# Stacking keys and queries by on-chip DMAs, with rows of their own for the maxima, in a gated cross-attention and mixture-of-experts kernel

## The chip, the cores and the metric

One Trainium2 chip, all 8 cores, in one launch. The batch of 32 is cut into 8 times 4; every core runs the same program on its own four batch elements and there is no exchange between cores. The metric is the device time of the slowest core in microseconds (us).

## What is computed

For each batch element x and its context c are 64 channels by 256 positions. The first half is a cross-attention with 8 heads of 8 channels over the channels-first layout; the second is a feed-forward block of 8 experts with the two best experts of each row, in which a row is one channel of x and its 256 positions are the features.

```python
x = x + tanh(g_xattn[0]) * xattn(layernorm(x), ctx)
x = x + tanh(g_ffn[0]) * ffn(layernorm(x))

# xattn: q = Wq x + bq, k = Wk c + bk, v = Wv c + bv, rotary on q and k over positions
scores = einsum('bhtc,bhsc->bhts', q, k) / sqrt(8)
out = einsum('bhts,bhsc->bhtc', softmax(scores), v)      # then Wo out + bo
# ffn: w = softmax over the two largest of x Wg^T, spread to 8 experts
h = silu(x W1[e]^T) * (x W2[e]^T)                         # 176 hidden units, 8 experts
y = y + w[..., e:e+1] * (h W3[e]^T)
```

## The kernel before

A core's four batch elements are two pairs; a pair fills 128 partitions (2 times 64 channels). The 16 heads of a pair are cut into four groups of 4 heads (`GH`, `GPP`), so there are eight groups (`GROUPS`), numbered through both pairs. Each engine has one hand-written program, in order, and the engines meet by semaphores alone; what is written later on an engine, or on SP's DMA queue, waits for what is written earlier.

**Projection and rotation.** PE projects K, Q and V of each pair with block-diagonal weights (`project`, line 264). The rotary product of the first pair is made on DVE (`rotate`, lines 731 to 761), that of the second on GpSimd (`rotate(i)`, lines 969 to 982) from copies that ACT makes (`copy_rope`, line 569). Each rotated tensor is split into a rounded part `kq_hi` and a remainder `kq_lo`, so that fp32r products keep nearly full precision.

**Stacking.** A head has only 8 channels. For a group, four heads stand in four blocks of 32 partitions (`Q`), and each block holds three terms of 8 rows (high, low, high against high, high, low). PE makes this layout by selection matrices `sel_r` (`stack_k`, `stack_q`, lines 295 and 304) in PSUM; ACT copies the stacked Q to `qS` (`copy_q`, line 587), and copies each head's 24 rows of K into a tile `kM` in which all other rows are fixed (`mask_k`, line 593, four times a group). `kM` has three buffers. Rows 24 and 25 of each block are ones in `kM` and carry the negated row maximum, in two bf16 parts.

**Scores.** Per head PE makes the scores with positions of Q on partitions (`score`, line 316); DVE takes the maximum over keys (`row_max`, line 765), one head at a time; `split_max` (lines 776 and 779) makes the two bf16 parts in `mpl`; PE adds them transposed onto the stacked Q in PSUM (`add_max`, line 326); ACT copies the sum to `qM` (`copy_qm`, line 604). With it PE makes the transposed scores, from which the maximum is already taken (`score_t`, line 338), ACT takes the exponential (`expo`, line 610), and PE weighs V (`weigh`, line 352), with a column of ones in `vE` for the sum. DVE turns the result back, divides, and turns it again (`normalise`, lines 786 to 796), once a group. Order on PE, lines 488 to 526: a group's scores stand between the transposed scores of the group before and the weighing of the one before that.

**Output and feed-forward.** `project_out(p)` (line 361) gives a pair's attention output, DVE adds it to x and takes the second normalisation's moments (lines 801 to 808), GpSimd makes the inverse root (`inverse_root`, lines 965 and 967), DVE normalises (812), PE transposes (`turn_x2`, line 368), ACT and DVE split into high and low (615, 818). Then PE runs `up` (line 376), `turn_h` (413) and `down` (423) for both pairs, three products for each in fp32r.

**Weights.** The up weights come in eight loads, the down weights in four, of 352 KB each, through four raw buffers (`RAW`, lines 242 to 248). GpSimd splits each into high and low (`split_up`, `split_down`, lines 990, 992, 997 and 999). A load into a used buffer waits on SP for the split of the load four before it: `sp.wait_ge(up_split, 1 + i - RAW)`. GpSimd's order is: fills, the inverse roots of the first normalisation, the second pair's rotation, `residual` for both pairs (line 986), eight `split_up`, `split_down(0)`, the inverse root of the second normalisation for pair 0, `split_down` 1 and 2, the inverse root for pair 1, `split_down(3)`.

Of the kernel before, what the change touches and what calls it, by code (L numbers as in the profile page):

```python
# [17 lines left out]
F32 = mybir.dt.float32  # L18
# [16 lines left out]
GROUPS = PAIRS * GPP  # L35
Q = P // GH
# [11 lines left out]
MROW = 3 * KCH  # L48
KBUF = 3
# [5 lines left out]
C_SEL, C_ID = 0, 4 * P  # L55
# [27 lines left out]
def constants():  # L83
    out = np.zeros((P, C_ALL), np.float32)

    rows = ((0, 1), (2,), (0, 2), (1,))
    sel = np.zeros((GPP, GH, KCH, 4, P), np.float32)
    for kind in range(4):
        for j in range(GH):
            for r in rows[kind]:  # L90
                for c in range(KCH):
                    sel[:, j, c, kind, Q * j + r * KCH + c] = 1.0
    out[:, C_SEL:C_SEL + 4 * P] = sel.reshape(P, 4 * P)
    out[:, C_ID:C_ID + P] = np.eye(P, dtype=np.float32)
    out[:, C_IOTA:C_IOTA + E] = np.arange(E, dtype=np.float32)
    return out


def build(nc, x, ctx_in, w_proj, table_a, table_c, gates, w_o, w_up, w_down, out):
# [3 lines left out]
    with ExitStack() as stack:  # L103
# [6 lines left out]
        def sem(name):  # L110
# [4 lines left out]
        wp = sb("wp", [P, 5, P])  # L115
        wo = sb("wo", [P, 2, C + 1])
# [6 lines left out]
        sel_r = sb("sel_r", [P, 4, GPP, P], F32R)  # L123
        ident_b, zeros_b = sb("ident_b", [P, P], BF16), sb("zeros_b", [P, 512], BF16)
# [11 lines left out]
        kq_hi, kq_lo = (sb(n, [P, PAIRS, 2, T], F32R) for n in ("kq_hi", "kq_lo"))  # L136

        vE = sb("vE", [P, PAIRS, TC, 2 * HEADS, Q])
        qS = sb("qS", [P, KBUF, T], F32R)
        kM = sb("kM", [P, KBUF, GH, T], F32R)  # L140
        qM = sb("qM", [P, 2, T], F32R)
        negm = sb("negm", [P, 2, GH, TC])
        mpl = sb("mpl", [P, 2, TC, P], BF16)
        probs = sb("probs", [P, 2, GH, TC, T])
        oT = sb("oT", [P, 2, T])
        rden = sb("rden", [P, 2, T // Q, 1])
        att = sb("att", [P, PAIRS, GPP, T])
# [18 lines left out]
        s_bank = [bank("s_bank0"), bank("s_bank1")]  # L166
        st_bank = [bank("st_bank0"), bank("st_bank1")]
        stk_bank = [bank("stk_bank0"), bank("stk_bank1")]
        pv_bank, aux = bank("pv_bank"), bank("aux")

        u_bank, v_bank = [s_bank[0], stk_bank[0]], [s_bank[1], stk_bank[1]]
# [10 lines left out]
        pool_consts, v_ones, sel_zeroed, sel_ready = sem("pool_consts"), sem("v_ones"), sem("sel_zeroed"), sem("sel_ready")  # L182
        k_zeroed, k_ones, ident_ready, tanh_g, gates_ready = (
            sem("k_zeroed"), sem("k_ones"), sem("ident_ready"), sem("tanh_g"), sem("gates_ready"))
# [4 lines left out]
        rope = [sem("rope0"), sem("rope1")]  # L189
        k_rest = sem("k_rest")  # L190
        rope_copied, v_copied = sem("rope_copied"), sem("v_copied")
        k_stacked, q_stacked = sem("k_stacked"), sem("q_stacked")
        k_masked, q_copied = sem("k_masked"), sem("q_copied")

        scored, reduced, m_split, m_added = sem("scored"), sem("reduced"), sem("m_split"), sem("m_added")
# [16 lines left out]
        ROPE = 5  # L212

        def k_stack(n):

            return stk_bank[n % 2 if n else 1][:, T:2 * T]
# [14 lines left out]
        def _(sp):  # L231
            sp.dma_start(ct[:, 0, :], c_d[0]).then_inc(c_in[0], 16)
            sp.dma_start(wp[:, 0:2, :], w_proj[:, 0:2, :]).then_inc(wp_in[0], 16)
            sp.dma_start(xt[:, 0, :], x_d[0]).then_inc(x_in[0], 16)
            sp.dma_start(wp[:, 2:5, :], w_proj[:, 2:5, :]).then_inc(wp_in[1], 16)
            sp.dma_start(tab[:], table_a).then_inc(tab_in, 16)
            sp.dma_start(xt[:, 1, :], x_d[1]).then_inc(x_in[1], 16)
            sp.dma_start(ct[:, 1, :], c_d[1]).then_inc(c_in[1], 16)
# [3 lines left out]
            for i in range(UP_LOADS):  # L242
                if i >= RAW:
                    sp.wait_ge(up_split, 1 + i - RAW)
                sp.dma_start(load_raw(i), up_piece(w_up, i)).then_inc(up_in[i], 16)
            for i in range(DN_LOADS):
                sp.wait_ge(up_split, 1 + UP_LOADS + i - RAW)
                sp.dma_start(load_raw(UP_LOADS + i), dn_piece(w_down, i)).then_inc(dn_in[i], 16)
# [6 lines left out]
        def _(pe):  # L255
            def warm(n, to=s_bank[0]):

                for _ in range(n):
                    pe.matmul(to[:], zeros_b[:, 0:P], zeros_b[:], start=True, stop=True)

            def project(i, r, src, to, done):


                pe.matmul(to[:, r * T:(r + 1) * T], wp[:, 2 * i + r, :], src, start=True, stop=True).then_inc(done, 1)  # L264
# [10 lines left out]
            def project_v(p):  # L275
                for s in range(TC):
                    mm = pe.matmul(pv_bank[:, p * T + s * P:p * T + (s + 1) * P], ct[:, p, s * P:(s + 1) * P], wp[:, 4, :],
                                   start=True, stop=True)
                mm.then_inc(v_proj, 1)


            def stack_k(n):
                p, g = n // GPP, n % GPP
                if p == 0:
                    pe.wait_ge(k_rest, 1)
                else:
                    pe.wait_ge(rope[1], ROPE)
                if n < GPP:
                    pe.wait_ge(sel_ready, g + 1)
                if n == 1:  # L290
                    pe.wait_ge(k_masked, GH)
                if n >= 2:
                    pe.wait_ge(qm_copied, n - 1)
                for part, src in enumerate((kq_hi, kq_lo)):
# [13 lines left out]
            def score(n, h):  # L308

                pe.wait_ge(k_masked, 4 * n + h + 1)  # L310
                if h == 0:
                    pe.wait_ge(q_copied, n + 1)
# [777 lines left out]
```

## Time and profile before

| | |
|---|---|
| median of three runs | 94.37 us (93.05 to 94.63) |
| the profiled execution's own time | 93.05 us |
| its span, slowest core (core 5) | 90.4 us (cores 87.9 to 90.4) |
| mean granted clock of PE on that core | 0.960 |
| PE busy | 75.4 us, 83% of the span |
| DVE busy | 69.5 us, 77% |
| ACT busy | 51.7 us, 57% |
| GpSimd (POOL) busy | 46.1 us, 51% |
| DMA | 3463 packets, 6.20 MB |

The profile is one execution, taken on its slowest core. Times inside it run from the span's start. The engines are PE (matmul), PEld (weight load), DVE, ACT, POOL, and SP for the DMA queue; "L316" is line 316 of the kernel. The time of the execution holds 2.65 us that lie outside the span.

### The profile page before, as it was taken

The numbers are of one execution on the slowest core, as the hardware profiler recorded it, in microseconds if no ns is written. First come the engines' busy times: TensorE is split into PE (matmuls) and PEld (weight loads), VectorE is DVE, ScalarE is ACT, GpSimd is POOL, SyncE is SP. The second block draws the span as 40 slices with busy tenths as digits, with TensorE's granted clock in tenths as the row PEclk, the third lists the DMA queues.
The fourth block names the chain that finished last, engine by engine and source line by source line (L and its number), as shares of the span: only waits on it lengthen the run. The fifth ranks groups of instructions, "written<-read, shape, count | busy, mean of one in ns | idle before, by whom it ended". The sixth has DMA issues, their size and how long they took to land.

```text
span 90.4 us, 1668 instructions; the slowest of 8 cores (87.9 to 90.4 us)
## 1 busy us (share of the span) xinstructions
PE 75.4 (83%) x549; PEld 58.6 (65%) x549; DVE 69.5 (77%) x170; ACT 51.7 (57%) x115; POOL 46.1 (51%) x53
## 2 busy tenths in 40 slices
PE   4930599687959997969699799999999999999950
PEld 1510489564837774747476445769697999999940
DVE  5415988199898999999998887799998978578510
ACT  6590383878888997969689947713223242044200
POOL 7507348858999999999960007980029200000000
PEclk9997557999999999999999999999999999999999
DMA  2979991000006666455550000000000000001001
GB/s 45 130 202 271 301 287 76 0 0 0 0 0 167 150 102 157 130 140 140 154 160 0 0 0 0 7 0 0 0 0 0 7 0 0 0 0 58 4 0 58
DMA packets 3463, 6.20 MB, mean 69 GB/s; under 512 B 512, under 2 KB 1664, under 8 KB 3456
## 3 DMA queue, kind: packets, MB, share of 16 engines
q1 hardware_dynamic: 3456, 6.11, 26.4%
q8 instruction: 4, 0.07, 0.3%
q14 instruction: 3, 0.02, 0.1%
HBM read 5.85 MB, written 0.26 MB: 68 GB/s over the span
## 4 chain that ended last, share of the span: by engine, by line
PE 46%; DVE 30%; issue 7%; ACT 6%; DMA 5%; POOL 1%; SPq 1%; DVEq 0%; ACTq 0%; POOLq 0%
DVE negm L765 6%; DMA xt<-in_x_dram 5%; PE st_bank L338 5%; PE s_bank L316 5%; DVE mpl L779 5%; PE pv_bank L352 4%; PE aux L423 4%; PE pv_bank L423 4%; PE s_bank L376 4%; PE stk_bank L376 4%; DVE mpl L776 3%; PE st_bank L264 3%; ACT kM L593 2%; ACT probs L610 2%; PE st_bank L413 2%
## 5 line engine op out<-in xcount | busy, mean ns | idle before, releaser
L765 DVE TENSOR_REDUCE negm<-s_bank 128x2 f32<-128x512 f32 x32 | 21.5, 683 | 4.0 <-PE s_bank L316 3.5
L610 ACT ACTIVATE probs<-st_bank 128x512 f32<-128x512 f32 x32 | 18.4, 594 | 3.2 <-PE st_bank L338 2.9
L316 PE MATMUL s_bank<-kM,qS 128*128 128x256 f32 x64 | 13.7, 297 | 1.6 <-ACT qS L587 0.8
L338 PE MATMUL st_bank<-qM,kM 128*128 128x256 f32 x64 | 14.2, 309 | 0.7 <-ACT probs L610 0.6
L992 POOL TENSOR_TENSOR wup_lo<-w_raw,wup_hi 128x704 fp32r<-128x704 f32 (+1 forms) x8 | 13.7, 1713 | 0.7
L338 PEld LDWEIGHTS st_bank<-qM,kM 128*128 128x128 f32 x64 | 9.6, 188 | 6.4 <-issue 3.9
L593 ACT ACTIVATE kM<-stk_bank 24x256 fp32r<-24x256 f32 x32 | 11.9, 373 | 2.0 <-PE stk_bank L295 1.4
L316 PEld LDWEIGHTS s_bank<-kM,qS 128*128 128x128 f32 x64 | 9.6, 188 | 3.3 <-ACT kM L593 1.8
L965 POOL TENSOR_SCALAR veps<-mv 128x1 f32<-128x1 f32 x4 | 1.0, 242 | 19.1 <-DVE mv L808 14.3
L352 PE MATMUL pv_bank<-probs,vE 128*32 128x256 f32 x128 | 10.0, 390 | 0.0
L635 ACT ACTIVATE hT_hi<-st_bank 128x512 fp32r<-128x512 f32 (+1 forms) x6 | 3.4, 564 | 7.5 <-PE st_bank L413 7.5
L264 PE MATMUL st_bank<-xn,wp 128*128 128x256 f32 x8 | 3.2, 523 | 4.7 <-DVE xn L728 4.7
L999 POOL TENSOR_TENSOR wdn_lo<-w_raw,wdn_hi 128x704 fp32r<-128x704 f32 x4 | 6.9, 1716 | 0.3
L990 POOL TENSOR_SCALAR wup_hi<-w_raw 128x704 fp32r<-128x704 f32 (+1 forms) x8 | 6.3, 791 | 0.0
L264 PEld LDWEIGHTS st_bank<-xn,wp 128*128 128x128 f32 x8 | 1.8, 256 | 5.4 <-issue 5.2
L779 DVE TENSOR_TENSOR mpl<-negm,mpl 128x8 bf16<-128x8 f32 x8 | 5.1, 638 | 0.1
L326 PE MATMUL stk_bank<-ident_b,mpl 128*128 128x128 bf16 x16 | 2.3, 224 | 3.4 <-DVE mpl L779 3.4
L873 DVE TENSOR_TENSOR hT_lo<-st_bank,hT_hi 128x512 fp32r<-128x512 f32 (+1 forms) x6 | 3.8, 640 | 1.2 <-ACT hT_hi L635 1.2
L566 ACT ACTIVATE sel_r<-cst 32x512 fp32r<-32x512 f32 x4 | 2.5, 628 | 3.8 <-DMA cst<-in_table_c_dram 3.8
L604 ACT ACTIVATE qM<-stk_bank 128x256 fp32r<-128x256 f32 x8 | 3.1, 383 | 2.6 <-PE stk_bank L326 2.6
L628 ACT ACTIVATE rot_a<-s_bank 128x352 f32<-128x352 f32 x4 | 1.8, 460 | 4.4 <-PE s_bank L376 4.4
L376 PE MATMUL stk_bank<-wup_hi,xT_hi 128*128 128x352 f32 x16 | 4.2, 342 | 0.0
(123 smaller groups left out, 189.2 us busy)
## 6 DMA issues: line engine op xcount, KB each, us to landing
w_raw<-in_w_up_dram SPq DMA_DIRECT2D x6, 352.0 KB, 3.8
w_raw<-in_w_down_dram SPq DMA_DIRECT2D x4, 352.0 KB, 4.0
w_raw<-in_w_up_dram SPq DMA_DIRECT2D x2, 356.0 KB, 7.1
cst<-in_table_c_dram SPq DMA_DIRECT2D x1, 324.0 KB, 6.5
tab<-in_table_a_dram SPq DMA_DIRECT2D x1, 258.5 KB, 5.6
ct<-in_ctx_dram SPq DMA_DIRECT2D x2, 128.0 KB, 3.8
xt<-in_x_dram SPq DMA_DIRECT2D x2, 128.0 KB, 5.2
out_dram<-res SPq DMA_DIRECT2D x2, 128.0 KB, 2.0
```

Of the source, the lines that this page charges most:

```text
L264: pe.matmul(to[:, r * T:(r + 1) * T], wp[:, 2 * i + r, :], src, start=True, stop=True).then_inc(done, 1)
L316: mm = pe.matmul(s_bank[h % 2][:, t * T:(t + 1) * T], qS[:, n % KBUF, t * P:(t + 1) * P], kM[:, n % KBUF, h, :], start=True, stop=True)
L338: mm = pe.matmul(st_bank[h % 2][:, s * T:(s + 1) * T], kM[:, n % KBUF, h, s * P:(s + 1) * P], qM[:, n % 2, :], start=True, stop=True)
L352: mm = pe.matmul(pv_bank[Q * j:Q * j + Q, 0:T], vE[:, p, s, g * GH + j, :], probs[:, n % 2, j, s, :], start=(s == 0), stop=(s == TC - 1))
L376: mm = pe.matmul(to, a[i](k), b[j](k), start=(first and n == 0 and k == 0), stop=(last and n == 2 and k == KD - 1))
L423: mm = pe.matmul(y_bank[p][:, 0:T], a[:, j % HBUF, i * P:(i + 1) * P], w[:, b0 + i, :], start=(b0 + i == 0 and m == 0), stop=(b0 + i == FC ...
L593: nc.scalar.activation(kM[rows, n % KBUF, j, :], k_stack(n)[rows], ACT.Identity).then_inc(k_masked, 1)
L610: nc.scalar.activation(probs[:, n % 2, h, :, :].rearrange("p s t -> p (s t)"), st_bank[h % 2][:], ACT.Exp, scale=SCALE).then_inc(exp_done, 1)
L765: nc.vector.tensor_reduce(negm[:, n % 2, h, :], s_bank[h % 2][:].rearrange("p (t s) -> p t s", t=TC), AX.X, ALU.max, negate=True).then_inc ...
L779: nc.vector.tensor_tensor(lo, src, hi, ALU.subtract).then_inc(m_split, 1)
L992: nc.gpsimd.tensor_tensor(up_piece(wup_lo, i), load_raw(i), up_piece(wup_hi, i).bitcast(F32), ALU.subtract).then_inc(up_split, 1)
L999: nc.gpsimd.tensor_tensor(dn_piece(wdn_lo, i), load_raw(UP_LOADS + i), dn_piece(wdn_hi, i).bitcast(F32), ALU.subtract).then_inc(dn_split, 1)
```

## The change

- The selection matrices, the stacking matmuls and ACT's copies of stacked K and Q go. The rounded part and the remainder of rotated K and Q are written as three terms side by side into one tile `kq`. For each group SP issues four DMAs that copy a head's 24 rows from `kq` into `kM`, and one that copies 96 rows of Q into `qS`, all inside SBUF. Four heads now stand packed in rows 0 to 95; `kM` has four buffers (one for each group of a pair), `qS` eight.
- Rows 96 to 99 carry the negated maxima, one row a head, in fp32r. ACT fills `kM` with the fixed ones before (`fill_k`). DVE takes the maxima two heads at a time, straight into `mpl`; PE turns them by an fp32r identity into `aux` (`turn_max`), and ACT copies 32 rows of it into `qS` (`copy_max`). `split_max` goes; `score_t` reads `qS`.
- The weighings of two groups are added into one PSUM region, with columns of V side by side (`SLOTS`), and are normalised together: four normalisations instead of eight, and `project_out` has one product a batch element instead of two.
- The rounding of K (first pair) and of K and Q (second pair) moves to ACT (`round_qk`): the second pair's K is rounded after group 0's exponentials, its Q after group 1's. GpSimd's `remainder(i)` follows each rotation.
- Loads: x of pair 0 first on SP; both contexts and the Q and V weights on ACT's queue. The constant table shrinks to 136 columns. GpSimd's fills of `vE` and `mpl` stand ahead of the first inverse root. Weight loads 0 and 1 stand ahead of the first stacking, 2, 3 and 4 ahead of group 4's, 5 ahead of group 5's, 6 and 7 ahead of group 6's, the first down load ahead of group 7's.

```diff
         @block.sync
+            def stack_k(n):
+                p, g = n // GPP, n % GPP
+                sp.wait_ge(rounded[p], 2)
+                if p == 0:
+                    sp.wait_ge(k_rest, 1)
+                    sp.wait_ge(k_filled, g + 1)
+                else:
+                    sp.wait_ge(rope[1], 4)
+                    sp.wait_ge(scored_t, 4 * g + 4)
+                for j in range(GH):
+                    src = (g * GH + j) * KCH
+                    sp.dma_start(kM[j * KROWS:(j + 1) * KROWS, g, j, :].bitcast(F32),
+                                 kq[src:src + KCH, p, 0].bitcast(F32)).then_inc(stacked[n], 16)
+            def stack_q(n):
+                p, g = n // GPP, n % GPP
+                if p == 0:
+                    sp.wait_ge(rounded[0], 3)
+                    sp.wait_ge(rope[0], 8)
+                else:
+                    sp.wait_ge(rounded[1], 4)
+                    sp.wait_ge(rope[1], 8)
+                sp.dma_start(qS[0:MROW, n, :].bitcast(F32),
+                             kq[g * GH * KCH:(g + 1) * GH * KCH, p, 1].bitcast(F32)).then_inc(stacked[n], 16)
...
+            load_up(0)
+            load_up(1)
+            stack_k(0)
+            stack_q(0)
+            for n in range(1, GPP):
+                stack_k(n)
+                stack_q(n)
+            load_up(2)
+            load_up(3)
+            load_up(4)
+            stack_q(GPP)
+            stack_k(GPP)
+            load_up(5)
+            stack_q(GPP + 1)
+            stack_k(GPP + 1)
...
         @block.tensor
+            def score(n, i):
+                if i == 0:
+                    pe.wait_ge(stacked[n], STACKED)
...
+                for h in range(HP):
+                    for t in range(TC):
+                        mm = pe.matmul(s_bank[i][:, h, t * T:(t + 1) * T], qS[:, n, t * P:(t + 1) * P],
+                                       kM[:, n % GPP, HP * i + h, :], start=True, stop=True)
                 mm.then_inc(scored, 1)
+            def turn_max(n):
+                pe.wait_ge(reduced, 2 * n + 2)
...
+                for t in range(TC):
+                    mm = pe.matmul(turned(n)[:, t * P:(t + 1) * P], mpl[:, n % 2, t, :], ident_r[:], start=True, stop=True)
+                mm.then_inc(m_turned, 1)
...
             score(0, 0)
+            for r in range(2):
+                project_q(1, aux, r)
             pe.wait_ge(gates_ready, 1)
+            pe.wait_ge(rope_copied, 4)
             score(0, 1)
...
+            for n in range(2, last + 1):
                 score(n, 1)
                 score_t(n - 1, 0)
                 score_t(n - 1, 1)
                 weigh(n - 2, 0)
+                if n == last:
+                    project_out(0)
                 score_t(n - 1, 2)
+                if n < last:
+                    score(n + 1, 0)
+                weigh(n - 2, 1)
                 score_t(n - 1, 3)
+                turn_max(n)
...
         @block.scalar
+            def round_qk(p, i):
+                if p == 0:
+                    act.wait_ge(rope[0], (3, 6)[i])
+                else:
+                    act.wait_ge(rope[1], (3, 7)[i])
+                for term in ((0, 2), (0, 1))[i][(p == 0 and i == 1):]:
+                    nc.scalar.activation(kq[:, p, i, term, :], rot_a[:, p, i, :], ACT.Identity).then_inc(rounded[p], 1)
...
+            copy_max(0)
+            for h in range(GH):
+                expo(0, h)
+            round_qk(1, 0)
+            for n in range(1, last):
+                copy_max(n)
+                for h in range(GH):
+                    expo(n, h)
+                if n == 1:
+                    round_qk(1, 1)
...
         @block.gpsimd
+            def remainder(i):
+                pool.wait_ge(rope[1], 4 * i + 3)
+                pool.wait_ge(rounded[1], 2 * i + 1)
+                nc.gpsimd.tensor_tensor(kq[:, 1, i, 1 + i, :], rot_a[:, 1, i, :], kq[:, 1, i, 0, :].bitcast(F32),
                                         ALU.subtract).then_inc(rope[1], 1)
...
             rotate(0)
+            remainder(0)
             rotate(1)
+            remainder(1)
             pool.wait_ge(gates_ready, 1)
             for p in range(PAIRS):
                 residual(p)
```

## Rows read from the trace of the kernel before

**Rows 1.** The chain that ended last: its summary on the page, then pieces (start, us).

```profile
PE 46%; DVE 30%; issue 7%; ACT 6%; DMA 5%; POOL 1%; SPq 1%; DVEq 0%; ACTq 0%; POOLq 0%
...
12.16 1.71 PE aux L264 x4
...
28.67 0.57 PE pv_bank L352 x8
...
29.67 0.24 PE s_bank L316 x2
```

**Rows 2.** Groups by line and shape: busy us, mean ns | idle before.

```profile
L765 DVE TENSOR_REDUCE negm<-s_bank 128x2 f32<-128x512 f32 x32 | 21.5, 683 | 4.0 <-PE s_bank L316 3.5
L610 ACT ACTIVATE probs<-st_bank 128x512 f32<-128x512 f32 x32 | 18.4, 594 | 3.2 <-PE st_bank L338 2.9
...
L593 ACT ACTIVATE kM<-stk_bank 24x256 fp32r<-24x256 f32 x32 | 11.9, 373 | 2.0 <-PE stk_bank L295 1.4
...
L779 DVE TENSOR_TENSOR mpl<-negm,mpl 128x8 bf16<-128x8 f32 x8 | 5.1, 638 | 0.1
```

**Rows 3.** Timeline of the attention: start us, us, instruction [idle before].

```profile
34.82 0.28 PE L326 MATMUL stk_bank<-ident_b,mpl 128*128 128x128 bf16 x2 [0.59 <-DVE mpl L779]
...
45.03 0.28 PE L326 MATMUL stk_bank<-ident_b,mpl 128*128 128x128 bf16 x2 [0.90 <-DVE mpl L779]
...
48.56 0.19 DVE L779 TENSOR_TENSOR mpl<-negm,mpl 128x8 bf16<-128x8 f32 x1
...
49.11 0.29 PE L326 MATMUL stk_bank<-ident_b,mpl 128*128 128x128 bf16 x2
...
54.16 0.29 PE L326 MATMUL stk_bank<-ident_b,mpl 128*128 128x128 bf16 x2
```

**Rows 4.** Windows at the start; behind POOL stand clock, DMA share, GB/s.

```profile
10.00:12.00 2.00, 1.89 (x5) 1.56 (x6) 1.80 (x5) 1.49 (x3) 0.39 (x1) 0.50 0.95 305
...
14.00:16.00 2.00, 2.00 (x19) 1.86 (x18) 1.66 (x6) 0.74 (x2) 1.83 (x3) 0.79 0.08 31
```

**Rows 5.** Timeline of the start.

```profile
2.57 0.43 SPq L236 DMA_DIRECT2D tab<-in_table_a_dram  x1
...
9.89 0.47 DVE L735 SCALAR_TENSOR_TENSOR rot_a<-st_bank,tab 128x256 f32<-128x256 f32 x1
...
10.11 2.05 PE L264 MATMUL st_bank<-xn,wp 128*128 128x256 f32 x4 [4.71 <-DVE xn L728]
...
10.78 0.42 DVE L740 TENSOR_TENSOR rot_a<-rot_a,rot_b 128x256 f32<-128x256 f32 x1
...
11.61 0.73 POOL L1010 TENSOR_TENSOR kq_lo<-rot_a,kq_hi 128x256 fp32r<-128x256 f32 x1 [1.79 <-DVE kq_hi L744]
```

**Rows 6.** DMA issues on the page: count, KB each, us to landing.

```profile
w_raw<-in_w_up_dram SPq DMA_DIRECT2D x6, 352.0 KB, 3.8
...
tab<-in_table_a_dram SPq DMA_DIRECT2D x1, 258.5 KB, 5.6
...
out_dram<-res SPq DMA_DIRECT2D x2, 128.0 KB, 2.0
```

**Rows 7.** The raw weights' tile: issue ns min/median/max, first and last start.

```profile
L248 SPq DMA_DIRECT2D w_raw<-in_w_down_dram x4: 328/328/328, 36.5 to 44.2; - x4
```

**Rows 8.** Timeline of GpSimd, as in rows 3.

```profile
22.74 0.94 POOL L986 TENSOR_SCALAR xres<-xt,tgo 128x256 f32<-128x256 f32 x2
...
23.65 0.79 POOL L990 TENSOR_SCALAR wup_hi<-w_raw 128x712 fp32r<-128x712 f32 x1
...
26.22 0.78 POOL L990 TENSOR_SCALAR wup_hi<-w_raw 128x712 fp32r<-128x712 f32 x1
...
54.56 0.23 POOL L965 TENSOR_SCALAR veps<-mv 128x1 f32<-128x1 f32 x1 [7.84 <-DVE mv L808]
```

**Rows 9.** Timeline of the tail, as in rows 3.

```profile
58.06 0.48 PE L376 MATMUL s_bank<-wup_hi,xT_hi 128*128 128x360 f32 x2
...
64.34 1.08 PE L361 MATMUL aux<-att,wo 128*64 128x256 f32 x8
```

More of the change, by code:

```diff
@@ L84, in constants @@
     out = np.zeros((P, C_ALL), np.float32)
[L86 to L93, printed above, removed]
     out[:, C_ID:C_ID + P] = np.eye(P, dtype=np.float32)
@@ L241, in _ @@
             sp.dma_start(wo[:], w_o).then_inc(small_in, 16)
[L242 to L248, printed above, removed]
+            load_up(0)
[13 more added lines that the diff above has]
+            stack_k(GPP + 1)
+            load_up(6)
+            load_up(7)
+            stack_q(GPP + 2)
+            stack_k(GPP + 2)
+            load_down(0)
+            stack_q(GPP + 3)
+            stack_k(GPP + 3)
+            for i in range(1, DN_LOADS):
+                load_down(i)
             for p in range(PAIRS):
@@ L357, in project_out @@
             def project_out(p):
-                pe.wait_ge(norm_steps, 4 * GPP * (p + 1))
-                for g in range(2):
-                    for b in range(2):
-                        mm = pe.matmul(aux[b * C:(b + 1) * C, 0:T], wo[:, g, 0:C], att[:, p, 2 * b + g, :],
-                                       start=(g == 0), stop=(g == 1))
+                pe.wait_ge(norm_steps, 8 * (p + 1))
+                if p == 0:
+                    pe.wait_ge(qm_copied, GROUPS - 1)
+                for b in range(2):
+                    mm = pe.matmul(aux[b * C:(b + 1) * C, 0:T], wo[:, 0:C], att[:, 2 * p + b, :], start=True, stop=True)
                 mm.then_inc(o_done, 1)
@@ L641, in _ @@
-            for j in range(GH):
-                rows = slice(Q * j, Q * j + Q)
-                last = nc.scalar.activation(kM[rows, :, j, :], kM[rows, :, (j + 1) % GH, :].bitcast(F32), ACT.Identity, bias=1.0)
-            last.then_inc(k_ones, 1)
-            act.wait_ge(cst_in, 16)
-            act.wait_ge(sel_zeroed, 1)
-            for g in range(GPP):
-                copy_sel(g)
+            fill_k(0)
+            fill_k(1)
+            round_qk(0, 0)
             act.wait_ge(small_in, 32)
@@ L692, in _ @@
+            copy_max(last)
             expo(last, 0)
@@ L880, in _ @@
             nc.vector.memset(zeros_b[:], 0.0).then_inc(zeros_ready, 1)
[L881 to L882 removed]
+            nc.vector.memset(qS[MROW:].bitcast(F32), 0.0).then_inc(q_zeroed, 1)
             norm_stats(0)
```

433 lines of the change are left out of this document (154 added, 279 removed).

## The prediction

> **What bounds the kernel now.** I read the summary of the chain first, then its pieces in order, then the groups of instructions, the timeline and the windows by stretch. The chain is PE for 46% and DVE for 30% [rows 1]. From 58.06 us on, the feed-forward tail is PE without a gap, up to the last down projection; its only switches are small. So the question is when that tail starts, and what is taken out of it.
>
> Before it stands the attention, eight groups of four heads. I use the matmul that adds the maxima (line 326) as its clock: it starts at 34.82, 45.03 and 49.11 us and, for the last group, at 54.16 [rows 3]. Two groups take 10.21 us, 5.1 each, while GpSimd splits weights; the group for which GpSimd has run dry takes 4.08. The difference is in DVE's small operations: the second half of the split of the maxima, 8 elements a row, has a mean of 0.638 us [rows 2], where in the group that meets no GpSimd work it takes 0.19 [rows 3]. A group now holds on DVE four maxima of 0.683 (2.73 us), the split and a whole normalisation; on ACT four exponentials of 0.594 (2.38 us) and four masked copies of K of 0.373 (1.49), with two more copies as wide [rows 2]; on PE, by the pace in the chain, 8 score matmuls at 0.12 (0.94), as many transposed ones of the same shape (0.94), 16 weighing ones at 0.071 (1.14), and the stacking and adding of about 0.75 [rows 1].
>
> **The change, part by part.** In a group: the four masked copies, the copy of the stacked Q and the four stacking matmuls go (ACT -1.9 us, PE -0.47). Four maxima become two of double width; the rows show 512 columns at 0.683, so 1024 lie between about 1.1, if part of that is fixed, and 1.37; I take 1.3, so DVE keeps 2.6. The split goes, and half of the normalisations. What remains is PE 3.4 us, ACT 2.75, DVE about 3.3. The turning of the maxima is now fp32r; two matmuls of 128 columns cost at least the old 0.23 pair and at most a pair of 256 columns with their loads, 0.4; I take 0.3. In the order of the new code the third transposed score, the next group's score (0.47) and a weighing (0.57) stand ahead of the fourth transposed score, which makes ACT wait some 0.6 us before its fourth exponential; then the copy of the maxima (0.37) and a transposed score (0.25) stand in line before the next exponential. So a group takes 2.4 + 0.6 + 0.37 + 0.25 + handovers of 0.2 = 3.8 us instead of 4.1 to 5.1. Taken alone that is worth some 7 us over the attention.
>
> The other side is where stacking now comes from. Each group needs five DMAs on SP's queue (four for K, one for Q). None of this kind is in the trace. Issue: 0.328 us is the shortest that a load shows [rows 7], 0.43 the usual one at the start [rows 5]; with the 0.04 between issues, 0.37 to 0.47 each. Issue to landing: 2.0 us for the output's store and 3.8 for a weight load [rows 6]; nothing here is quicker than 2.0, but nothing here is as small (24 rows of 1 KB) or stays on the chip, so its lower bound is only the issue and some tenths, say 1.0. I take 2.0, the row with the least data ahead of it. Now the walk.
>
> *First group.* x comes first and the vE fill has moved off the way, so xn is early; but the rotation needs the cos/sin table, issued at 2.57 and landing 5.6 later, at 8.2 [rows 5, 6]. The bytes in front of it stay about the same (the K weights, x, and the second queue's share), so I keep 8.2, where the rotation of K started at 9.89 [rows 5]. Products and sum take 1.3 (9.89 to the end of the add at 11.20): 9.5. ACT's rounding 0.37, GpSimd's remainder 0.73 [rows 2, 5] and handovers: 10.7. Five issues at 0.47 and 2.0: the first group is stacked at D = 15.05.
>
> *To the end of group 1's exponentials.* Score 0.47, Q projection of the second pair (0.85 at full clock, half of the 1.71 of rows 1), its two copies 0.8, score 0.47, maximum 1.3, turn 0.3, copy 0.37, transposed score 0.25, four exponentials 2.4, two roundings 0.75, copy and score 0.62, group 1's exponentials with their gap 3.0, and a dozen handovers 0.7: 12.2. PE will have been idle some 5 us before D. In the trace its projection resumes after 4.71 us idle [rows 5] at a granted clock of 0.50, the 1.2 GHz level, and the clock is back at 1.00 only inside the 14 to 16 us window [rows 4], nearly 5 us later. Two scores and the projection at half speed: +1.6. E1 = 28.85.
>
> *GpSimd.* Here is the step that decides. Remainder of Q for the second pair waits for ACT's rounding, which ACT does only after group 1's last exponential; behind it in GpSimd's queue stand the residual (0.94 [rows 8]) and all weight splits. So the splits start at S = E1 + 0.37 + 0.73 + 0.94 + 0.1 = 31.0, against 23.65 before [rows 8].
>
> *Group 4's stacking.* SP has load five of the up weights ahead of it, which waits for the first split (2.57 a piece, 23.65 to 26.22 [rows 8]). Then the load's issue, five issues at 0.37, and the landing: R = 31.0 + 2.57 + 0.05 + 2.2 + 2.0 = 37.8. PE asks for it at E1 + 2.6 = 31.5. The trace of before has no such hole; this is 6 us in which PE, and ACT and DVE behind it, stand. After it PE's clock is at half again. Up to the turn of group 3: 1.3 us of PE, doubled; and some 2 us more at half speed in group 4: +2.2 in all. Then four groups at 3.8: the last turn is at 37.8 + 1.3 + 2.2 + 15.2 = 56.5, where it was 54.16. The stacks of groups 5 to 7 follow one or two splits apart and land 0 to 3 us before they are asked for.
>
> *Into and in the tail.* From the last turn to the first up matmul it was 3.9 us [rows 3, 9]. Now turn 0.3, two weighings 1.14, two transposed scores 0.5, the transposition of x 0.45, copy 0.38, split 0.42 and handovers 0.2: 3.4, so -0.5. The output projections halve: the second, 1.08 us [rows 9], stands in the tail: -0.5. The halved normalisations there lie beside PE and are worth nothing; if PE were quicker they would be 1.3. The inverse root of the second normalisation stands in GpSimd's queue behind nine splits: S + 9 x 2.57 = 54.1, where it used to be free 7.84 us early and started at 54.56 [rows 8]. It does not bind at 56.5, but it is a floor for everything below.
>
> Sum: +2.35 - 0.5 - 0.5 = +1.35 on the profiled execution (span 90.4, its own time 93.05, 2.65 around the span), so 94.4 there. That execution is the quickest of the three shown; against their median of 94.37 the same difference gives 95.7 us, 1.4% more.
>
> The Trainium skill ("DMA: Bandwidth & Descriptors", Latency and other measured facts) says that a DMA issued from SP or ACT has its first byte after about 0.6 us, and that the round trip to the target memory, worst with HBM, is most of the fixed cost. By that rule an on-chip copy would land well under 2.0; no row here shows one. At 1.0 us D and R would each come 1.0 earlier, 93.7 in all. By the same page (Rules for kernel authors), transfers under 64 KB pay mostly overhead, which speaks against 40 small copies; by the 2.0 of the store the sum is as above.
>
> **Rivals.**
> *Quick start and full clock, faster.* Copies land in 1.0 and are issued at 0.37, and PE does not fall to half clock. D = 10.7 + 1.85 + 1.0 = 13.55, E1 = 25.75, S = 27.9, R = 33.7, last turn 50.2; then the inverse root, S + 23.1 = 51.0, binds (it starts 0.4 after the turn's time), as if the turn were at 50.6: -3.6 - 1.0 = 89.8. The clock alone gives -3.8 (91.9), the landing alone -2.0. For it: nothing shows copies as slow as loads. Against: the idle of PE before D is there in any case, and the row shows what followed such an idle.
> *The copies queue behind the load, slower.* Group 4's five copies are issued right behind 352 KB on the same 16 DMA engines. If they land like a load, 3.8 instead of 2.0, R is 1.8 later: 97.5. It decides from a landing of about 2.6 us on (the 2% line is at 96.3). For it: loads that queue at the start take 5 to 7 us. Against: the last copy is issued over 2 us after the load.
> *GpSimd is the bound, no change.* The hole is short, because group 4's data is there when asked for, but the root waits for nine splits at 54.1 against 54.56: -0.46 - 0.5 = 93.4. For it: nine splits are certain once S is. Against: SP's order puts the first split ahead of the copies.
>
> **How the numbers follow.** My forecast 0.38, quick start 0.27, queueing 0.23, GpSimd's bound 0.12. A 2% difference, 1.9 us, is about what a measurement tells from none. Around 95.7 the forecast's own range is 94 to 97.5: two thirds within 2%, a third slower. Queueing is nearly all slower, the quick start faster but for its slowest fifth, GpSimd's bound nearly all within 2%. Faster 0.24, same 0.40, slower 0.36. The range is 91.0 to 98.5: below lies only the whole of the first rival, above a landing over 4.5 us.
>
> **What would show it.** PE idle for 5 to 8 us before the first score of group 4, released by a DMA into kM, and a granted clock near 0.5 behind it; turns of the maxima 3.7 to 4.0 us apart elsewhere; the first split of weights at 29 to 33 us; first score at about 15; a landing near 2 us for kM; no wait for an up or down split in the tail. Wrong: no hole, or one under 3 us; groups over 4.3 us apart; a landing over 3 us; the split starting before 27 us.

## The result, and the profile after

The changed kernel takes 104.55 us in the median of 12 runs (103.95 to 104.88), the kernel before 94.54 (12 runs, 92.67 to 95.31). The ratio is 1.1205, with a 95% interval of 1.1137 to 1.1272: 12% slower, where 1.4% was forecast, and above the predicted range. In some executions, whatever the kernel, the cores of a die show a lower clock than the others and the time is longer; the ratios, and the times below that name fewer runs than were made, leave these out (by the ratio the kernel before takes 93.3). The profiled execution took 104.24 us, with a span of 102.5 on its slowest core, core 4.

From the page of that core, the summary of the chain (as in [rows 1]) and the granted clock of PE in 40 slices of the span, in tenths:

```profile
PE 55%; DVE 12%; DMA 10%; ACT 7%; SPq 6%; issue 4%; POOL 4%; DVEq 0%; POOLq 0%
...
PEclk9995885555555699655589999999999999999999
```

The groups by line and shape, as in [rows 2]:

```profile
L718 DVE TENSOR_REDUCE mpl<-s_bank 128x4 fp32r<-128x1024 f32 x16 | 19.5, 1226 | 27.6 <-PE s_bank L335 27.1
L579 ACT ACTIVATE probs<-st_bank 128x512 f32<-128x512 f32 x32 | 18.1, 596 | 25.1 <-PE st_bank L356 25.1
...
L335 PE MATMUL s_bank<-kM,qS 128*128 128x256 f32 x64 | 14.7, 372 | 12.3 <-DMA kM<-kq 7.6 <-DMA qS<-kq 3.7 <-ACT rot_b L561 1.0
```

The new DMAs' issues, from the view of tile `kM` (ns min/median/max, first and last start in us):

```profile
L236 SPq DMA_DIRECT2D kM<-kq x32: 683/684/872, 11.0 to 57.0; - x32
```

The same from the view of tile `qS`:

```profile
L247 SPq DMA_DIRECT2D qS<-kq x8: 610/624/643, 14.1 to 54.0; - x8
```

The work that went is gone: DVE was busy 69.5 us and is 55.5, ACT 51.7 and 39.3. But both now sit idle for over 25 us, and PE waits 12.3 us ahead of its scores. The chain of waits shows for whom. From the end of the exponentials of group 1:

```profile
35.56 0.42 ACT kq L554
...
36.11 0.72 POOL kq L913
...
36.93 0.94 POOL xres L918 x2
...
37.88 0.77 POOL wup_hi L922
...
38.71 1.70 POOL wup_lo L924
...
40.43 0.33 SPq L253
...
40.85 0.62 SPq L247
...
43.84 2.21 DMA kM<-kq
...
46.10 1.22 PE s_bank L335 x4
```

Here 10.5 us pass without a matmul on the chain: ACT's rounding of Q, GpSimd's remainder, residual and first split, then SP, which had been held by the load waiting for that split (L253), its five copies, and the landing of the last one. PE had work beside it for the first 3 us. The timeline of the same core, to be read beside [rows 3]:

```profile
16.41 1.22 PE L335 MATMUL s_bank<-kM,qS 128*128 128x256 f32 x4 [3.69 <-DMA qS<-kq]
...
22.87 0.69 PE L347 MATMUL aux<-ident_r,mpl 128*128 128x128 f32 x2 [0.46 <-DVE mpl L718]
...
34.83 0.44 PE L347 MATMUL aux<-ident_r,mpl 128*128 128x128 f32 x2
...
46.10 1.22 PE L335 MATMUL s_bank<-kM,qS 128*128 128x256 f32 x4 [7.61 <-DMA kM<-kq]
...
54.05 0.34 PE L347 MATMUL aux<-ident_r,mpl 128*128 128x128 f32 x2
58.38 0.34 PE L347 MATMUL aux<-ident_r,mpl 128*128 128x128 f32 x2
...
67.12 0.34 PE L347 MATMUL s_bank<-ident_r,mpl 128*128 128x128 f32 x2
```

The last turn of the maxima is 12.96 us later than before (67.12 against 54.16); from there on only 0.9 us is won back. Of the 67 us, 7.61 are the hole. A further part shows in the windows (columns as in [rows 4]), first of core 4:

```profile
16.40:20.40 4.00, 2.97 (x9) 2.10 (x9) 1.23 (x1) 0.84 (x2) 0.00 (x0) 0.50 0.29 52
20.40:24.00 3.60, 3.14 (x13) 2.84 (x14) 2.36 (x2) 0.38 (x1) 0.00 (x0) 0.50 0.29 54
...
28.00:32.00 4.00, 3.58 (x18) 2.25 (x18) 1.84 (x2) 2.48 (x6) 2.83 (x4) 0.50 0.51 146
32.00:34.00 2.00, 2.00 (x14) 1.19 (x13) 0.68 (x1) 0.60 (x1) 0.00 (x0) 0.50 0.00 0
34.00:36.00 2.00, 1.79 (x12) 1.35 (x8) 0.72 (x2) 0.94 (x3) 0.00 (x0) 0.74 0.00 0
```

The same windows on core 5, which in the same execution was 4.2 us quicker:

```profile
16.40:20.40 4.00, 2.93 (x8) 2.03 (x8) 1.23 (x1) 0.59 (x2) 0.07 (x1) 0.50 0.25 51
20.40:24.00 3.60, 2.37 (x16) 2.05 (x17) 2.46 (x3) 0.62 (x2) 0.00 (x0) 1.00 0.26 53
...
28.00:32.00 4.00, 3.82 (x34) 2.50 (x34) 1.72 (x3) 2.53 (x6) 2.12 (x3) 1.00 0.58 168
```

The granted clock is the last column but two. Both cores begin at 0.50, the 1.2 GHz level, after PE has waited 3.69 us on core 4 and 5.97 on core 5. Core 5 is back at 1.00 from 20.4 us on; core 4 stays at 0.50 until about 35 us, as the 0.74 of its last window shows. The core with the longer wait has the shorter stay.

### The profile page after: what moved, and what is told of

The parts are those of the page before. It is cut to its first block, busy times and chain, and to the rows that moved or that the text cites. A ratio compares the mean times of both kernels' runs of the same rounds, so it can differ in the third digit from the quotient of the medians.

```text
span 102.5 us, 1510 instructions; the slowest of 8 cores (98.3 to 102.5 us)
## 1 busy us (share of the span) xinstructions
PE 79.2 (77%) x504; PEld 60.9 (59%) x504; DVE 55.5 (54%) x119; ACT 39.3 (38%) x80; POOL 42.6 (42%) x52
## 4 chain that ended last, share of the span: by engine, by line
PE 55%; DVE 12%; DMA 10%; ACT 7%; SPq 6%; issue 4%; POOL 4%; DVEq 0%; POOLq 0%
PE st_bank L356 12%; PE pv_bank L371 9%; PE s_bank L395 9%; PE s_bank L335 8%; DMA wp<-in_w_proj_dram 5%; SPq L236 4%; PE pv_bank L442 4%; PE aux L442 4%; PE st_bank L306 3%; ACT probs L579 3%; DMA qS<-kq 2%; DMA kM<-kq 2%; PE st_bank L432 2%; DVE h L807 2%; PE aux L306 2%
## 5 line engine op out<-in xcount | busy, mean ns | idle before, releaser
L718 DVE TENSOR_REDUCE mpl<-s_bank 128x4 fp32r<-128x1024 f32 x16 | 19.5, 1226 | 27.6 <-PE s_bank L335 27.1
L335 PE MATMUL s_bank<-kM,qS 128*128 128x256 f32 x64 | 14.7, 372 | 12.3 <-DMA kM<-kq 7.6
L335 PEld LDWEIGHTS s_bank<-kM,qS 128*128 128x128 f32 x64 | 12.3, 267 | 13.5 <-DMA kM<-kq 7.8
L356 PE MATMUL st_bank<-qS,kM 128*128 128x256 f32 x64 | 16.3, 367 | 2.9 <-ACT qS L573 2.5
L356 PEld LDWEIGHTS st_bank<-qS,kM 128*128 128x128 f32 x64 | 11.3, 234 | 11.3 <-issue 7.1
L395 PE MATMUL s_bank<-wup_hi,xT_hi 128*128 128x352 f32 (+1 forms) x32 | 8.3, 342 | 0.4 <-DVE xT_lo L760 0.4
L395 PE MATMUL s_bank<-wup_lo,xT_hi 128*128 128x352 f32 (+1 forms) x32 | 7.7, 323 | 0.0
L395 PE MATMUL s_bank<-wup_hi,xT_lo 128*128 128x352 f32 (+1 forms) x32 | 7.7, 323 | 0.0
L896 POOL TENSOR_SCALAR veps<-mv 128x1 f32<-128x1 f32 x4 | 0.9, 226 | 16.2 <-DVE mv L750 13.2
L807 DVE SCALAR_TENSOR_TENSOR h<-s_bank,wrow,rot_b 128x176 f32<-128x176 f32 x16 | 5.6, 393 | 0.8
L395 PEld LDWEIGHTS s_bank<-wup_hi,xT_hi 128*128 128x128 f32 x32 | 5.2, 189 | 1.4 <-issue 0.8
L395 PEld LDWEIGHTS s_bank<-wup_hi,xT_lo 128*128 128x128 f32 x32 | 5.6, 188 | 0.0
L395 PEld LDWEIGHTS s_bank<-wup_lo,xT_hi 128*128 128x128 f32 x32 | 5.6, 188 | 0.0
```

Of the source, the lines that this page charges most:

```text
L335: mm = pe.matmul(s_bank[i][:, h, t * T:(t + 1) * T], qS[:, n, t * P:(t + 1) * P], kM[:, n % GPP, HP * i + h, :], start=True, stop=True)
L356: mm = pe.matmul(st_bank[h % 2][:, s * T:(s + 1) * T], kM[:, n % GPP, h, s * P:(s + 1) * P], qS[:, n, :], start=True, stop=True)
L395: mm = pe.matmul(to, a[i](k), b[j](k), start=(first and n == 0 and k == 0), stop=(last and n == 2 and k == KD - 1))
L718: nc.vector.tensor_reduce(mpl[:, n % 2, :, at:at + HP].rearrange("p t h -> p h t"), s_bank[i][:].rearrange("p h (t s) -> p h t s", t=TC), ...
L807: last = nc.vector.scalar_tensor_tensor(h[:, p, e * HID:(e + 1) * HID], v_bank[m % 2][:, v0 + i * HID:v0 + (i + 1) * HID], wrow[:, p, e:e ...
```

## The experiments

Each is an edit of the changed kernel, unless it says otherwise. Theory 1 is that of the prediction: a hole, set by Q's late rounding and by SP's order, with the clock behind its waits.

**Both roundings early.**

```diff
+            round_qk(1, 0)
             copy_rope(1)
+            round_qk(1, 1)
             copy_max(0)
             for h in range(GH):
                 expo(0, h)
-            round_qk(1, 0)
...
-                if n == 1:
-                    round_qk(1, 1)
```

> ACT's rounding of the second pair moves ahead of the first copy of the maxima. Theory 1 (the order of the queues makes the hole): in the changed kernel PE stands 7.6 us before group 4's first score, because the copies wait on SP for GpSimd's first weight split, which waits for a rounding that ACT does only after group 1's exponentials. With the rounding early the splits start at about 25 us instead of 37.8, the hole is under 1 us, the two roundings leave the chain (0.7 us each), and the half clock behind the hole goes too (2 to 3 us): 104.5 - 7.6 - 1.4 - 2.5 = 93. Theory 2 (the clock and the copies carry the loss, the hole only shows it): what is saved is given back by waits elsewhere, 98 to 101.

Measured: 91.90 us (91.32 to 92.24, 4 runs) beside 92.08 of before (one run of seven). Two lines of ACT's program are worth 12.6 us. Timeline of its slowest core:

```profile
16.72 1.22 PE L335 MATMUL s_bank<-kM,qS 128*128 128x256 f32 x4 [4.56 <-DMA qS<-kq]
...
32.50 0.33 PE L347 MATMUL aux<-ident_r,mpl 128*128 128x128 f32 x2
36.82 0.33 PE L347 MATMUL aux<-ident_r,mpl 128*128 128x128 f32 x2
...
54.21 0.34 PE L347 MATMUL s_bank<-ident_r,mpl 128*128 128x128 f32 x2
```

And GpSimd's timeline on the same core:

```profile
24.77 0.79 POOL L921 TENSOR_SCALAR wup_hi<-w_raw 128x712 fp32r<-128x712 f32 x1
```

The first split starts at 24.77 instead of 37.84, PE waits for no copy after the first score, and the hole is gone. The time is that of the kernel before, as far as its one run tells, and so is the last turn (54.21 against 54.16). So what the DMAs cost and what the other parts gave cancel, and the 7 us over the attention that the prediction gives those parts alone don't show. No run parts the stacking from the other changes.

**Copies ahead of the load.** On SP `load_up(4)` goes behind group 4's stacking.

```diff
-            load_up(4)
             stack_q(GPP)
             stack_k(GPP)
+            load_up(4)
```

> On SP's queue group 4's five copies go ahead of weight load 4, nothing else changes. Theory 1: they no longer wait for the first split (2.57 us) nor for the load's issue (0.5); the hole shrinks from 7.6 to about 4.6 us: 104.5 - 3.0 = 101.5, and if the shorter idle spares the clock, 99.5. Theory 3 (the copies queue on the DMA engines behind the load): landing, 2.2 us now, falls too, below 1.6. Theory 2: under 1 us.

Measured: 101.44 us (101.03 to 101.56). The hole shrinks, and small waits for later copies appear, as PE's timeline on the slowest core shows:

```profile
42.23 1.08 PE L335 MATMUL s_bank<-kM,qS 128*128 128x256 f32 x4 [3.72 <-DMA kM<-kq]
...
48.69 0.74 PE L335 MATMUL s_bank<-kM,qS 128*128 128x256 f32 x4 [0.80 <-DMA kM<-kq]
```

So SP's order holds 3.9 us of the hole, of which 3.1 reach the time; the rest hangs on the rounding. The landing didn't fall, as theory 3 asked: from the end of the last issue to PE's start it is 1.63 us here (SP's timeline: 37.66 + 2.94 = 40.60) and 1.58 in the changed kernel (41.58 + 2.94 = 44.52).

**A warm PE in both waits.** Fifteen matmuls of zeros instead of one before the first score, and 34 more in the hole.

```diff
-            warm(WARM_FIRST, s_bank[0][:, 0, :])
+            warm(15, s_bank[0][:, 0, :])
...
+                if n == 3:
+                    pe.wait_ge(reduced, 2 * n + 1)
+                    warm(34, s_bank[0][:, 0, :])
                 if n < last:
                     score(n + 1, 0)
```

> Only PE's idle time is filled: 15 matmuls on zeros instead of 1 before the first score, 34 in the hole before group 4's first score. Theory of the clock: the granted clock stays at 1.00 from 12 to 50 us on every core; the stretch from group 0's stacking to the end of group 1's exponentials falls from 19.3 us on the slowest core to about 14, and the 3 us behind the hole lose 1.5 to 2.5; the hole keeps its 7.6 us: 104.5 - 7 = 97.5. Rival (the low clock belongs to the stage's sparse use of PE, not to the idle time): the clock falls again within the first groups and the time changes by under 2 us, or grows, as the added matmuls stand in the way at half clock.

Measured: 99.37 us in one run of five (all five: 99.37 to 102.38). In this execution, the profiled one, the clock was 0.98 to 1.00 on all cores. So a full clock throughout takes away 4.9 us in the profiled executions (104.24 to 99.37), and not the 7 that the theory asked for.

**The same at the start alone.** Only the first of the two edits.

> The kernel after with fifteen matmuls of zeros instead of one before the first score, and nothing in the hole; no other edit. Clock theory: what PE does in its first wait decides at which clock groups 0 and 1 run. Then the end of group 1's exponentials, the first weight split and the score of group 4 all come 4 us earlier on the slowest core (the split at 33 to 34 us), and the time is about 101. Rival (the half clock in groups 0 and 1 is hidden by DVE and ACT, and what the run with both sets of zeros gained came from the fill in the hole): within 1 us of the kernel after, 104.

Measured: 98.90 us in two runs of four (all four: 98.78 to 101.12), ratio to before 1.0739 [1.066, 1.0817]. The third turn comes at 29.70 and the first split at 32.67 on core 0, one of the two slowest, 5.1 and 5.2 us before core 4 of the changed kernel. The rest is as it was (PE's timeline):

```profile
40.93 1.22 PE L335 MATMUL s_bank<-kM,qS 128*128 128x256 f32 x4 [7.62 <-DMA kM<-kq]
```

The clock theory holds for the start, and a little more than it expected came of it. The zeros in the hole bought nothing beside it: from the score of group 4 to the last turn it was 20.8 us without them and 20.5 with them, where a wait of 1.31 for group 6's copies came up. The two profiled executions took 99.02 and 99.37.

**K's rounding early, Q's late.**

```diff
+            round_qk(1, 0)
             copy_rope(1)
             copy_max(0)
             for h in range(GH):
                 expo(0, h)
-            round_qk(1, 0)
```

> The kernel after with one of its two late roundings undone: ACT rounds the second pair's K at once after its rotation's products, while Q is still rounded behind group 1's exponentials. Theory 1 (the hole is set by GpSimd's queue, whose last blocked entry is Q's remainder): the first weight split still waits for Q's rounding, so it starts at about 37 us, the hole stays 7 to 8 us, and the time stays within 1.5 us of the kernel after, about 104. Rival (each late rounding blocks its share, or K's blocks the second rotation, which then makes everything behind it late): the split comes 3 us or more earlier and the time falls to about 100.

Measured: 101.53 us in two runs of four (all four: 101.47 to 101.59), ratio to before 1.1024 [1.0968, 1.1081]. GpSimd on core 4, one of its slowest:

```profile
20.95 0.73 POOL L908 TENSOR_TENSOR rot_a<-rot_a,rot_b 128x256 f32<-128x256 f32 x1
33.96 0.72 POOL L913 TENSOR_TENSOR kq<-rot_a,kq 128x256 fp32r<-128x256 f32 x1 [12.28 <-ACT kq L554]
...
35.70 0.79 POOL L922 TENSOR_SCALAR wup_hi<-w_raw 128x712 fp32r<-128x712 f32 x1
```

The rotated Q is ready at 21.7 and lies there for 12.3 us; the split still follows Q's rounding and PE's hole is still 7.62. That part is as theory 1 has it. Its time was wrong: 3.0 us went, and the split came 2.1 earlier. On cores at full clock the third turn follows the second by 4.32 us instead of 4.93, as 0.71 of rounding no longer stands between two groups of exponentials; on core 4 the clock also rose some 3 us earlier (0.58 in the window of 28 to 32 us and 1.00 from 32 to 34, where core 4 of the changed kernel has 0.50 in both). How much of the 3.0 is the one and how much the other wasn't told apart. K's late rounding is then worth about 3 us and Q's 9.6 (101.53 to 91.90).

**The three edits together** (both roundings, the copies first, fifteen zeros at the start).

> The three together (early rounding, group 4's copies ahead of load 4, 15 matmuls on zeros before the first score). If the hole and the clock are all that is lost and the copies' issue (0.74 us each, 3.7 a group) is hidden behind a group's 4.3 us: last turn of the maxima at about 53 us, tail 35.5 behind it, span 88.5, time 91, 3 to 4% below the kernel before. If the issue of the copies is a bound of its own, groups follow each other at 4.3 to 4.9 us, released by a DMA, and the time stays at 94 to 97.

Measured: 90.77 us (90.55 to 91.76). With the roundings early the others add 1.1 us where alone they had 3.1 and 5.7 (104.55 to 98.90). The 3.1 were part of a hole that is no longer there. The 5.7 came only in part: on core 7, the slowest, the turn of group 0 still took 0.69 us in spite of the zeros, as it did on cores 0 and 2; it takes 0.44 at full clock, on all eight cores of the run with the zeros at the start alone. On cores 3, 4 and 5, whose mean clock was 0.996 to 1.00, PE instead waited for copies into `kM`, for up to 0.81 us, and turns stood up to 5.4 us apart. So the expectation's second case, groups released by a DMA, came up on the cores at full clock, and the time was that of its first.

**The loads alone, in the kernel before.** After's loads on two queues and its early fill of `vE`, with stacking as before.

```diff
+            act.dma_start(ct[:, 0, :], c_d[0]).then_inc(c_in[0], 16)
+            act.dma_start(wp[:, 2:5, :], w_proj[:, 2:5, :]).then_inc(wp_in[1], 16)
+            act.dma_start(ct[:, 1, :], c_d[1]).then_inc(c_in[1], 16)
```

> The kernel before with the changed kernel's start alone: x first, contexts and the Q and V weights on ACT's queue, and the vE fill ahead of the first inverse root (the tables keep their sizes). xn no longer waits (in the trace of before it ran 1.86 us, held by the fill, and ended at 9.97), but the rotation needs the cos/sin table, which lands at 8.2 either way; the rotation of K starts at about 8.3 instead of 9.9. If that start is what counts: the first score 1.5 us earlier than 17.2 to 17.5, time 93.0. If the table of constants, which the selection matrices need (10.5 us), or the order of PE's projections counts: no change, 94.3.

Measured: 92.30 us (five of ten runs) beside 92.47 (six of thirteen), ratio 1.0014 [0.9938, 1.0091]. No difference is shown, though the first rotation starts at 8.20 there instead of 9.89, and the first score at 14.51 instead of 17.47; the last adding of the maxima is at 54.1, as before. In the kernel before, the new loads cost nothing and gain nothing that lasts.

**The shape of the copy.** K's copies read 24 rows of one term each instead of 8 rows of three, so that the stacked K lacks a head's other terms and the scores are not those of the reference.

> The changed kernel, but each K copy takes 24 neighbouring partitions with one row each instead of 8 partitions with three rows side by side, so source and destination have the same shape; the terms of K are then other rows than the reference needs, all counts and sizes stay. If the 0.684 us of an issue come from splitting 3 KB runs over 24 rows, the issue falls to the loads' 0.43 or below. If they come from the copy's source being on the chip, or from the number of engines that take part, it stays at 0.6 to 0.7.

Measured: issues of 713/718/1017 ns, a span of 103.0 and one time of 104.84. The long issue doesn't come from the source's shape. Whether it comes from the source being on the chip or from the number of engines that take part stays open.

**The order in a group.** On top of the three edits: on PE the second weighing and the fourth transposed score ahead of the next group's score; on DVE the first step of a normalisation ahead of the maximum.

```diff
-                if n < last:
-                    score(n + 1, 0)
                 weigh(n - 2, 1)
                 score_t(n - 1, 3)
+                if n < last:
+                    score(n + 1, 0)
                 turn_max(n)
```

> The three edits of e4_all, and PE's order in a group changed: the next group's score moves behind the fourth transposed score, and DVE turns a finished region before the next maximum instead of after it. In e4_all the turns are 4.32 us apart, and ACT waits about 0.9 us for the transposed score behind that score and the weighing. If this order is what makes a group 4.3 us: 3.4 to 3.6 us a group, 3.5 to 4 us over the attention, 87.0. If PE's own work or the copies' issue (3.7 us a group) is the bound: 3.9 or more, 89.5 to 90.8.

Measured: 88.99 us in three runs of four (all four: 88.61 to 90.39), ratio to before 0.9589 [0.9393, 0.9784], better than the three edits and short of what was expected. PE, on the timeline of its slowest core, core 1 at a clock of 1.00, now waits for copies in the second half:

```profile
43.53 0.34 PE L347 MATMUL aux<-ident_r,mpl 128*128 128x128 f32 x2
...
48.09 0.74 PE L335 MATMUL s_bank<-kM,qS 128*128 128x256 f32 x4 [0.99 <-DMA kM<-kq]
```

SP's timeline shows why (start, time from the first issue's start to the last one's end):

```profile
32.62 0.63 SPq L247 DMA_DIRECT2D qS<-kq  x1
33.36 2.90 SPq L236 DMA_DIRECT2D kM<-kq  x4
36.30 1.03 SPq L253 DMA_DIRECT2D w_raw<-in_w_up_dram  x2
37.43 0.63 SPq L247 DMA_DIRECT2D qS<-kq  x1
```

From one Q copy to the next 4.81 us pass, and the queue issues nearly all the time: 3.5 us of copies and 1.0 of loads. At that point issuing is the bound. On core 7, where the turn of group 0 took 0.69, PE comes later to each group and waits for no copy after the first; its turns are 3.87 apart.

**Part of group 0's copies on ACT's queue.** On top of that ACT issues group 0's last K copy and its Q copy.

> As e7_order, and of group 0's five copies the last of K and the one of Q are issued by ACT, so that SP issues three. The issue costs 0.74 us a copy; SP is done 1.5 us earlier, ACT 1.3 us later with what stands behind it (the fills of groups 2 and 3, the second pair's copies). If the issue is the cost: first score at 15.2 instead of 16.5, 86.0. If the two queues hinder each other or ACT's delay counts: no change against e7_order or 0.5 us slower.

Measured: 88.93 us (88.51 to 88.93, 4 runs), ratio 0.9587 [0.9473, 0.9701]: no different from the 88.99 of the last one, and 4% better than before by the ratio. PE's timeline of the slowest core:

```profile
16.37 0.74 PE L334 MATMUL s_bank<-kM,qS 128*128 128x256 f32 x4 [1.41 <-DMA qS<-kq]
...
20.78 1.19 PE L334 MATMUL s_bank<-kM,qS 128*128 128x256 f32 x8 [2.80 <-ACT rot_b L560]
22.80 0.69 PE L346 MATMUL aux<-ident_r,mpl 128*128 128x128 f32 x2 [0.84 <-DVE mpl L723]
...
36.02 0.34 PE L346 MATMUL aux<-ident_r,mpl 128*128 128x128 f32 x2
39.88 0.33 PE L346 MATMUL aux<-ident_r,mpl 128*128 128x128 f32 x2
```

The first score follows the first copy's issue by 4.2 to 4.5 us on the eight cores, where it was 5.4 to 5.6 in the last run: some 1.1 of the 1.5 us are saved. They are given back on ACT, whose copies for the second pair come later: PE waits 2.7 to 3.1 us for them instead of 1.02, and on all eight cores the turn of group 0 takes 0.69. So ACT's delay counts, as the expectation's second case has it. The turns then stand 3.88 us apart and no copy is waited for after the first, as on core 7 of the last run.

The Trainium skill ("DMA: Bandwidth & Descriptors", Rules for kernel authors) says that spreading DMAs over issuing engines gains no bandwidth and saves only issue time on the sequencer. The trace agrees: what was saved is issue time on SP, 0.73 us a copy, and ACT had to spend it.

## Why the prediction missed

The chain was foreseen as it ran: the rounding of Q after group 1, GpSimd's queue, SP's order, a hole before group 4, half clock behind it. Its sizes were not. Term by term, on the slowest core, the miss of the last turn (67.12 - 56.5 = 10.6 us) is:

- *First group, D:* 15.05 forecast, 16.41 measured, +1.35. The first copy is issued at 10.97 (10.7 forecast, +0.3). The last of the five is issued at 14.13: four issues at 0.79 in the mean, and 0.73 in the later groups, where all five were taken at 0.47 from loads [rows 5, 7], +0.8. Its data is there 2.23 after its issue began, its issue included, and PE starts 0.05 later, +0.3.
- *To the end of group 1's exponentials, E1:* D + 13.8 forecast; the last of them ends at 35.66, D + 19.25, so +5.45. This is the step that failed most: "the clock is back ... nearly 5 us later", for 1.6 us. From the first score to the third turn it was 18.4 us on core 4, 14.1 on core 5, 15.1 to 17.8 on the other six, and 13.2 with a warm start (core 0). So the half clock costs 0.9 us where it ends early and 5.2 where it doesn't; against the 1.6 that is +3.6. The other 1.8 is work at full clock that I had too short: with the warm start the same stretch took 14.0, where 12.2 was forecast for a full clock.
- *To the first split, S:* 2.15 forecast, 2.18 measured.
- *To the score of group 4, R:* 6.8 forecast, 8.26 measured, +1.4. The split is 2.59 (2.57). From the load's issue at 40.43 to that of the last copy at 43.84 it is 3.41, where 2.2 was taken for the issues together, at 0.37 each; then 2.21 and a handover. PE's hole of 7.6 (6 forecast) is the same at either clock, in three kernels.
- *From R to the last turn:* 18.7 forecast, 21.0 measured, +2.3. The turns are 4.33 us apart at full clock, not 3.8. ACT is the chain there, and its timeline sums to that:

```profile
54.88 0.38 ACT L573 ACTIVATE qS<-aux 32x256 fp32r<-32x256 f32 x1
55.85 1.09 ACT L579 ACTIVATE probs<-st_bank 128x512 f32<-128x512 f32 x2 [0.59 <-PE st_bank L356]
57.11 0.60 ACT L579 ACTIVATE probs<-st_bank 128x512 f32<-128x512 f32 x1 [0.17 <-PE st_bank L356]
58.58 0.60 ACT L579 ACTIVATE probs<-st_bank 128x512 f32<-128x512 f32 x1 [0.88 <-PE st_bank L356]
```

The waits are 1.64 us in all; I had 0.6 and 0.25, and 0.2 for handovers. The fourth exponential waits 0.88 for the score and the weighing ahead of it, and with the order changed the same wait was 0.4 and the pace 3.88.
- *Into and in the tail:* last turn to first up matmul 4.0 instead of 3.4; from there to the end 31.35 against 32.34 before, -1.0 where -0.5 was forecast. Together +0.1.

That makes 10.7 us on the span. Of these 0.9 don't reach the time of the profiled execution, as 1.74 us lie outside the span instead of 2.65: 104.24 where 94.4 was forecast. The 1.3 that the prediction adds for the median of before has no counterpart, as the changed kernel's median is only 0.3 above its profiled execution.

The other prices held: the maximum of double width 1.226 us (1.3), the turn 0.34 (0.3). Of the signs that the prediction calls wrong one came, groups over 4.3 us apart. The floor that the second inverse root sets didn't bind: it started at 67.15, after 6.54 us idle.

Of the rivals, the quick start is refuted by all its conditions, landing, issue and clock. The 1.0 us landing, towards which the first-byte time of the Trainium skill and its HBM as the slowest target point ("DMA: Bandwidth & Descriptors", Latency and other measured facts), was not met: the chain has 2.21 us from the issue of the last K copy, 2.23 from that of group 0's Q, so the measurement decides for the 2.0 of the store. Copies queueing behind the load is refuted too: that landing came right behind a load of 352 KB, and it was no shorter with the copies ahead of the load. Of the 40 copies that the prediction calls small, the eight of Q carry 96 KB. GpSimd's bound is refuted by its idle time.

No single term put the time out of the range. Without the 3.6 us of the clock it would be about 100.9 (104.55 - 3.6), and the run with the warm start, at 98.90, is above 98.5 too. The range allows for one rival at a time; but the issue, the clock, the work at full clock and the pace were all taken too short, and they add up. For the clock I priced a state by a single row: [rows 4] shows one return of the clock, and I took its length for all cores. The slowest of eight sets the time, so a long stay had to be in the sum.

## What to carry to other kernels

Where a DMA or a slow engine's queue takes over a step, look for the last small instruction ahead of it on another engine, and put that instruction before any long loop: here 0.7 us of ACT's program, the rounding of Q, stood behind two groups of exponentials and cost 9.6 us. Count DMA issue as work of its queue, with the price of the kind of copy issued, and ask per stage what share of its pace it is. When a change opens waits on PE, price the half clock by its longest stay over the cores, and don't add the gains of two cures for one wait. Issue moved to another engine's queue delays what stands behind it there: look first who waits for that.

## What the runs showed of the hardware

- A copy inside SBUF of 24 rows and 24 KB holds SP's queue for 0.684 us, one of 96 rows and 96 KB 0.62; a weight load of 352 KB holds it 0.33 to 0.58, 0.43 in the median. Size isn't what sets the issue, nor the source's shape (0.718).
- A copy that never leaves the chip lands 2.2 us after its issue starts, no quicker than the store to memory (2.0 in [rows 6], 1.7 in the changed kernel's own profile).
- In one execution, ahead of the same score, PE waited 5.97 us on core 5 and 3.69 on core 4; core 5 was back at 1.00 within 4 us of that score and core 4 only after 18. With fifteen matmuls of zeros in that wait core 0 was at 1.00 from the first score on in the run with nothing else changed, and on all eight cores the turn of group 0 took 0.44. The same zeros didn't always do it: with the three edits together that turn took 0.69 on three cores, as on core 4 here. What tells them apart isn't shown.
- The multiplication of a normalisation takes 0.30 us and, where GpSimd works beside it, 1.32. DVE's timeline of the changed kernel, core 4:

```profile
51.80 1.32 DVE L734 TENSOR_TENSOR oT<-oT,rden 128x128 f32<-128x128 f32 x1
60.70 0.30 DVE L734 TENSOR_TENSOR oT<-oT,rden 128x128 f32<-128x128 f32 x1
```

The first ends at 53.12, just behind a product of GpSimd that ran from 51.28 to 52.97; beside the second GpSimd is idle. A third, at 67.72, took 0.29 although GpSimd was working on a single column, so not every instruction of GpSimd slows it. This is the pattern of [rows 2] and [rows 3], 0.638 against 0.19. The Trainium skill ("SBUF — State Buffer", SBUF: two separate sides) has DVE and GpSimd share a pair of ports under an exclusive lock, which the loser waits for; these rows agree, though no run here took GpSimd away to show it.
